# Attention in one global order for TensorE, with turned maxima and denominators moved by transfers and the diagonal cleared by Pool

## The diff under test

- TensorE follows one list for all batches (`ORDER`: s is a slot of the maxima's ring, p a probability unit, v a group with the values). The halves are taken in the order of `HALVES`: the short halves of batches 0 and 1, their long halves, the long halves of batches 2 and 3, and the short ones of these last.
- A probability unit now has two heads in a pair of banks and one exponential for both; two such pairs are used, the maxima's ring has three banks and the values keep one.
- The turned maxima come out on eight partitions, ScalarE copies them once, and transfers bring them into the queries' rows.
- The values carry sixteen columns of ones in place of one, transfers bring the denominators to the heads' rows, and the denominator matmul is gone. The multiplication by the inverse is Pool's, no longer VectorE's.
- The mask matmuls of the probabilities are gone; Pool clears the upper triangle of a diagonal group after the exponential, and the values wait for that. The mask of the maxima's scores stays on TensorE.
- The first pair's output projection, norm and routing are done at steps of that list (`CHAIN_AT`), its elementwise split and the split of the expert weights at others. In the experts, the second pair's chain begins with the last half's denominators.

```diff
-def ring_slots(units):
-    first = sum(u[0] < 4 for u in units)
-    slots, begin = [], []
-    for b in range(BATCH):
-        begin.append(len(slots))
-        own = [("unit", b, i) for i in range(len(units))]
-        own.insert(first + 2, ("turn", b, 0))
-        if b >= 2:
-            own.insert(9, ("den", b - 2, 1))
-            own.insert(5, ("den", b - 2, 0))
-        slots += own + [("turn", b, 1)]
-    return slots, begin + [len(slots)], first
+HALVES = [(0, 0), (1, 0), (0, 1), (1, 1), (2, 1), (3, 1), (2, 0), (3, 0)]
+TURN_LAG = 6
+SPLIT_AT = 52
+DEN_LAG = 9
+CHAIN_AT = {('wo', 0, 0): 34, ('wo', 0, 1): 62, ('var', 0, 0): 66, ('var', 0, 1): 67, ('route', 0, 0): 74, ('back', 0, 0): 86}
+ORDER = ("25s 2p 3s 2p s p s p 2s 2p s v 2s v s p s p s v s p 2s v p s p 2s p 2s p s v p 2s v 2s v 16s 2p s v 2s p 2s p "
+         "2s p 2s p s v s p 2s p v s p 2s v p s p s v p s p 2s p 2s 2p s v 2s v s p s 2p v p 2s v s p s p s v s p 2s p s "
+         "v s p 2s v s p s p 2s v p s p 2s v 2p 2s v p 4s v 5s 2p s v 2s p s p 2s p 2s p 2s v p 2s p s v s p 2s v p 2s p "
+         "s v p s p 3s 3p v 2s v p s p s v s p v s p s p 2s p 2s v 2s p s p 2s v s p 2s v 3p v p v 2p s 2p v p v 2p v 3p "
+         "v p v p v 2p v 4p v p 3v").split()
+def ring_plan(units, groups):
+    halves = {0: [i for i, u in enumerate(units) if u[0] < 4], 1: [i for i, u in enumerate(units) if u[0] >= 4]}
+    line, late = [], []
+    for k, (b, half) in enumerate(HALVES):
+        for i in halves[half]:
+            line.append(("unit", b, i))
+            late = [(lag - 1, t) for lag, t in late]
+            line += [t for lag, t in late if lag <= 0]
+            late = [(lag, t) for lag, t in late if lag > 0]
+        late.append((TURN_LAG, ("turn", k, 0)))
+    line += [t for lag, t in late]
+    steps = [(k, gi) for k, (b, half) in enumerate(HALVES) for gi, g in enumerate(groups) if g[0] == half]
+    last = {k: 2 * n + 1 for n, (k, gi) in enumerate(steps)}
+    dens, side = {}, {}
+    for k in range(len(HALVES) - 1):
+        dens.setdefault(last[k] + DEN_LAG - 1, []).append(k)
+    for name, n in CHAIN_AT.items():
+        side.setdefault(n, []).append(name)
+    slots, until, work, at, values = [], [], [], 0, 0
+    for word in ORDER:
+        for _ in range(int(word[:-1] or 1)):
+            if word[-1] == "p":
+                if until:
+                    until[-1] = len(slots)
+                for slot in side.get(len(until), []):
+                    work.append(("slot", len(slots)))
+                    slots.append(slot)
+                work.append(("prob", len(until)))
+                until.append(0)
+            elif word[-1] == "s":
+                work.append(("slot", len(slots)))
+                slots.append(line[at])
+                at += 1
+            else:
+                work.append(("value", values))
+                values += 1
+    until[-1] = len(slots)
+    return slots, work, until, steps, dens
...
-        masks = sb("masks", [P, 6, P], BF16)
+        masks = sb("masks", [P, 4, P], BF16)
...
-        negmax = sb("negmax", [P, 2, 4, P], F32R)
+        negmax = sb("negmax", [P, 2, 4, HEADS, 2], F32R)
+        placing = sb("placing", [2 * HEADS, 2, HALF], F32R)
...
-        def logit_bank(m):
-            return 4 + m % 3
         def slot_bank(*slot):
-            return (0, 1, 2, 7)[slots.index(slot) % 4]
+            return slots.index(slot) % 3
...
+            def maxima_to_queries(k):
+                b, half = HALVES[k]
+                sp.wait_ge(max_staged, k + 1)
+                for h in range(HEADS):
+                    r = CHAN * (h // 2) + 32
+                    sp.dma_start(cut(QT[r:r + 2, b, h % 2, :], half).bitcast(F32),
+                                 placing[2 * h:2 * h + 2, k % 2, :].bitcast(F32)).then_inc(max_placed[k % 2], 16)
+            def denominators(k):
+                b, half = HALVES[k]
+                sp.wait_ge(o_out, k + 1)
+                if k >= 2:
+                    sp.wait_ge(attn_ready, k - 1)
+                else:
+                    sp.wait_ge(den_blank, 1)
+                for h in range(HEADS):
+                    sp.dma_start(cut(rden, k % 2)[32 * h:32 * h + HD],
+                                 cut(attn_o[b], half)[32 * h + HD:32 * h + 2 * HD]).then_inc(den_in[k % 2], 16)
+            moves = [(-1, maxima_to_queries, 0)]
+            for n in range(NSTEP):
+                moves += [(n, maxima_to_queries, slot[1]) for slot in ring_after.get(n, []) if slot[0] == "turn" and slot[1]]
+                moves += [(n - 3, denominators, k) for k in dens_at.get(n, [])]
+            for n, move, k in sorted(moves, key=lambda m: m[0]):
+                move(k)
+            denominators(LATE)
...
+            def mask_probs(G):
+                pool.wait_ge(probs_ready, 2 * G + 2)
+                at = PT[:, G % 4, :, 0:P]
+                pool.affine_select(at, at, [[0, HEADS], [1, P]], ALU.is_ge, 0.0, base=0, channel_multiplier=-1).then_inc(masked, 1)
...
-            def denominators_log(b, c, bank):
-                n = den_index(b, c)
-                act.wait_ge(den_ready, n + 1)
-                if n >= 2:
-                    act.wait_ge(attn_ready, n - 1)
-                act.activation(cut(rden, n % 2), ps[:, bank, :], ACT.Ln).then_inc(den_log, 1)
-            def denominators_inverse(b, c):
-                n = den_index(b, c)
-                act.wait_ge(den_log, n + 1)
-                act.activation(cut(rden, n % 2), cut(rden, n % 2), ACT.Exp, scale=-1.0).then_inc(rden_ready, 1)
+            def denominators_log(k):
+                act.wait_ge(den_in[k % 2], 16 * HEADS * (k // 2 + 1))
+                act.activation(cut(rden, k % 2), cut(rden, k % 2), ACT.Ln).then_inc(den_log, 1)
+            def denominators_inverse(k):
...
-            def place_max(b, half):
-                act.wait_ge(max_turned, 2 * b + half + 1)
-                bank = slot_bank("turn", b, half)
-                for a in range(HEADS // KV):
-                    for r in (32, 96):
-                        act.activation(cut(QT[r:r + 4, b, a, :], half), ps[r:r + 4, bank, :], ACT.Identity,
-                                       scale=par("head_rows", slice(r, r + 4))[:, a:a + 1]).then_inc(maxima_placed, 1)
...
+            def place_max(k):
+                act.wait_ge(max_turned, k + 1)
+                if k >= 2:
+                    act.wait_ge(max_placed[k % 2], 16 * HEADS * (k // 2))
+                act.activation(placing[:, k % 2, :], ps[0:2 * HEADS, slot_bank("turn", k, 0), :], ACT.Copy).then_inc(max_staged, 1)
...
-                        for g in range(KV):
-                            act.wait_ge(logits_t, 2 * n + g + 1)
-                            act.activation(PT[:, G % 4, 2 * g + a, 0:w], ps[:, logit_bank(2 * n + g), 0:w], ACT.Exp,
-                                           scale=float(HD) ** -0.5).then_inc(probs_ready, 1)
...
+                act.activation(PT[:, G % 4, a::2, 0:w], ps[:, bank:bank + 2, 0:w], ACT.Exp,
+                               scale=float(HD) ** -0.5).then_inc(probs_ready, 1)
...
+                parts = negmax[:, half].rearrange("p j h part -> p part h j")
+                dve.tensor_scalar(parts[:, 0], maxima[:, half], -1.0, None, ALU.mult).then_inc(negmax_ready, 1)
+                dve.wait_ge(negmax_ready, 2 * k + 1)
+                dve.scalar_tensor_tensor(parts[:, 1], maxima[:, half], -1.0, parts[:, 0].bitcast(F32),
+                                         ALU.mult, ALU.subtract).then_inc(negmax_ready, 1)
...
-                if kind == "den":
-                    pe.wait_ge(o_out, 2 * b + i + 1)
-                    one(bank, par("den_sel"), cut(attn_o[b], i)).then_inc(den_ready, 1)
-                    return
...
+                    pe.wait_ge(negmax_ready, 2 * b + 2)
+                    half = HALVES[b][1]
                     for j in range(4):
-                        mm = pe.matmul(ps[:, bank, P * j:P * (j + 1)], negmax[:, i, j].bitcast(F32), par("ident"),
...
-            def prob_unit(b, gi, a):
+            def prob_unit(n):
+                G, a = divmod(n, 2)
+                k, gi = steps[G]
+                b = HALVES[k][0]
                 half, j = groups[gi]
-                n = 2 * (NG * b + gi) + a
-                banks = [logit_bank(2 * n + g) for g in range(KV)]
+                bank = 3 + 2 * (n % 2)
                 t0, t1 = max(HALF * half, P * j), HALF * (half + 1)
                 if n == 0:
                     pe.wait_ge(v_placed, 4)
                 if a == 0 and j == 0:
-                    pe.wait_ge(maxima_placed, 8 * b + 4 * half + 4)
-                diag = t0 == P * j
+                    pe.wait_ge(max_placed[k % 2], 16 * HEADS * (k // 2 + 1))
                 if n >= 2:
-                    pe.wait_ge(probs_ready, 2 * n - 2)
-                for part in range(2 if diag else 0):
-                    for g in range(KV):
-                        if g and not part and n:
```

(211 more changed lines are left out.)

233 lines of the change are left out of this document (73 added, 160 removed).

## The program it belongs to

```python
q = (h @ wq.T).reshape(Bx, Tx, NH, HD).transpose(0, 2, 1, 3)      # 4 x 1024 tokens, 4 heads of 16
k = (h @ wk.T).reshape(Bx, Tx, NKV, HD).transpose(0, 2, 1, 3)     # 2 key heads
v = (h @ wv.T).reshape(Bx, Tx, NKV, HD).transpose(0, 2, 1, 3)
q = q * cos + _rotate_half(q) * sin
k = k * cos + _rotate_half(k) * sin
k = jnp.repeat(k, NREP, axis=1)
v = jnp.repeat(v, NREP, axis=1)
scores = jnp.einsum('bhtd,bhsd->bhts', q, k) / jnp.sqrt(jnp.float32(HD))
scores = jnp.where(causal[None, None], scores, jnp.float32(-1e+30))
att = jax.nn.softmax(scores, axis=-1)
y = jnp.einsum('bhts,bhsd->bhtd', att, v).transpose(0, 2, 1, 3).reshape(Bx, Tx, Cx)
x = x + y @ wo.T
flat = _rmsnorm(x, ln2_w).reshape(-1, Cx)
probs = jax.nn.softmax(flat @ router_w.T, axis=-1)
tp, ti = jax.lax.top_k(probs, TOPK)
...
for e in range(NE):
    hh = jax.nn.silu(flat @ w1[e].T) * (flat @ w3[e].T)
    out = out + weights[:, e:e + 1] * (hh @ w2[e].T)
```

## The kernel as it stood

| | |
|---|---|
| time, median of 3 | 519.32 us (518.74 to 520.34) |
| the profiled execution | 520.91 us, its span 519.0 us |
| TensorE busy over the span | 426.2 us (82%) |
| VectorE busy | 276.8 us (53%) |
| ScalarE busy | 244.1 us (47%) |
| Pool busy | 87.0 us (17%) |
| mean granted TensorE clock | 0.906 |

### Profiler output for the unedited kernel

One profiled execution on the slowest core, in us unless ns is written; L12 is line 12 of the kernel. 1 busy time (PEld: TensorE's weight loads), 2 busy tenths in 40 slices (PEclk: granted clock), 3 DMA queues, 4 the chain that ended last, 5 costly groups with the idle time before them and its releaser, 6 DMA issues.

```text
span 519.0 us, 7683 instructions
## 1 busy us (share of the span) xinstructions
PE 426.2 (82%) x2974; PEld 218.3 (42%) x2974; DVE 276.8 (53%) x474; ACT 244.1 (47%) x455; POOL 87.0 (17%) x64
## 2 busy tenths in 40 slices
PE   2999867547997798888897868888888999999995
PEld 2665321122684454443443423333443444454452
DVE  0014636736765557557547834446675555555552
ACT  0026526057204367696677538774632343333331
POOL 9500000002400000000000214002420321221222
PEclk9999958679855879999979969999998999999998
DMA  8840002000456630000000001676080603300000
GB/s 306 354 164 1 0 0 71 11 1 0 81 96 102 103 85 2 2 1 1 1 1 0 3 1 32 134 172 155 9 165 4 174 11 98 76 4 9 11 0 21
DMA packets 13041, 31.98 MB, mean 62 GB/s; under 512 B 7229, under 2 KB 7485, under 8 KB 12493
## 3 DMA queue, kind: packets, MB, share of 16 engines
q1 hardware_dynamic: 8636, 29.52, 22.6%
q10 hardware_dynamic: 4368, 1.97, 1.4%
HBM read 21.39 MB, written 1.18 MB: 43 GB/s over the span
## 4 chain that ended last, share of the span: by engine, by line
PE 62%; DVE 15%; ACT 15%; issue 5%; DMA 1%; POOL 1%; POOLq 0%; DVEq 0%; SPq 0%; ACTq 0%
PE ps L1308 12%; PE ps L1338 10%; PE ps L1035 9%; PE ps L1225 6%; PE ps L1213 5%; PE ps L1029 5%; PE ps L1187 4%; ACT QT L655 3%; DVE work L998 3%; DVE small L878 3%; ACT early L669 3%; PE ps L1208 2%; PE ps L1168 2%; PE ps L1116 2%; PE ps L1350 2%
## 5 line engine op out<-in xcount | busy, mean ns | idle before, releaser
L878 DVE TENSOR_REDUCE small<-ps 128x1 f32<-128x512 f32 (+3 forms) x160 | 92.1, 631 | 57.6 <-PE ps L1187 56.6
L669 ACT ACTIVATE early<-ps 128x512 f32<-128x512 f32 (+3 forms) x192 | 83.2, 490 | 47.0 <-PE ps L1213 45.7
L704 ACT ACTIVATE early<-ps 128x512 f32<-128x512 f32 x96 | 56.4, 598 | 98.0 <-PE ps L1308 92.5
L1308 PE MATMUL ps<-QT,KT 64*128 64x512 f32 x576 | 85.6, 416 | 13.0 <-DVE work L998 7.4
L998 DVE TENSOR_TENSOR work<-early,ps 128x512 f32<-128x512 f32 x96 | 65.7, 687 | 47.2 <-PE ps L1308 24.9
L1035 PE MATMUL ps<-work,params 128*128 128x512 f32 (+2 forms) x120 | 62.3, 714 | 22.5 <-DVE work L775 12.2
L1308 PEld LDWEIGHTS ps<-QT,KT 64*128 64x128 f32 x576 | 51.5, 186 | 53.6 <-ACT early L704 26.8
L1338 PE MATMUL ps<-work,early 128*64 128x512 f32 x256 | 62.7, 611 | 0.8 <-DVE work L998 0.8
L1213 PE MATMUL ps<-QT,KT 64*128 64x512 f32 (+3 forms) x192 | 52.0, 449 | 7.4 <-ACT QT L655 6.0
L478 POOL TENSOR_TENSOR work<-work 128x512 f32<-128x512 f32 x24 | 30.8, 1282 | 144.6 <-DVE work L986 144.6
L1187 PE MATMUL ps<-KT,QT 64*128 64x512 f32 (+3 forms) x192 | 52.5, 453 | 0.3 <-DVE small L878 0.3
(11 more groups left out here) (132 smaller groups left out, 414.6 us busy)
## 6 DMA issues: line engine op xcount, KB each, us to landing
early<-routing_weights SPq DMA_DIRECT2D x32, 256.0 KB, 6.1
early<-in_x SPq DMA_DIRECT2D x2, 2304.0 KB, 17.7
early<-in_x SPq DMA_DIRECT2D x2, 2048.0 KB, 12.6
QT<-high SPq DMA_DIRECT2D x32, 64.0 KB, 2.4
QT<-high SPq DMA_DIRECT2D x8, 256.0 KB, 4.7
QT<-low SPq DMA_DIRECT2D x8, 256.0 KB, 5.1
work<-in_rope SPq DMA_DIRECT2D x2, 512.0 KB, 4.8
QT<-low SPq DMA_DIRECT2D x16, 64.0 KB, 2.5
```

The source lines that it names most:

```text
L669: act.activation(PT[:, G % 4, 2 * g + a, 0:w], ps[:, logit_bank(2 * n + g), 0:w], ACT.Exp, scale=float(HD) ** -0.5).then_inc(probs_ready, 1)
L704: act.activation(silu1[:, n % 4, :], ps[:, n % 2, :], ACT.Silu).then_inc(silu_ready, 1)
L878: dve.tensor_reduce(dst, src, AX.X, ALU.max).then_inc(maxed, 1)
L1308: return pe.matmul(ps[:, bank, :], w[rows, q, i, :], cut(t[k // 2], k % 2)[rows], start=term == 0, stop=term == 2)
```

## On the chip

Run time went up by 2.5%.

The change made the kernel slower: 531.76 us (529.16 to 534.54), against 519.03 us for the kernel before, a ratio of 1.0252 (1.0182 to 1.0322). The forecast was 491 us, between 475 and 507. In the profiled execution the span went from 519.0 to 532.8 us, by 13.8 us.

What follows compares the result with a forecast made beforehand. TensorE was taken to bound the attention: some 22 us of work off it, some 14 us of idle closed and 8 us added make 28 us off 519.3, so 491 us, between 475 and 507.

Steps and rivals of the forecast that it cites:

- The start: Start of the attention: the first probability waits for 25 score slots and a transfer, about 8 us more TensorE idling.
- The experts: Behind the attention, to 519.0 us: they stay as they are.
- The work off TensorE: Attention: mask and denominator matmuls leave TensorE, some 22 us of work, part of the masks' 20 running under other matmuls.
- The mask matmuls: Attention, probabilities: 24.4 us of summed busy time in 245 pieces, some 20 us of TensorE's order, less where overlapped.
- The denominator matmuls: Attention: seven matmuls of two passes each go, 0.70 us a pass, pipelined, estimated at 7 us off TensorE.
- The idle time closed: Attention: of the 28 us in which TensorE is idle, some 14 us are closed.
- The hole that was to close: Near the attention's end: 3.37 us of turned maxima and 2.39 us of issue on the chain should go.
- Pool as the strongest way to slower: Attention: clearings several times dearer than additions hold up value matmuls, 32 times 1 us, about 523 us; slower 0.08.

## Looking back

### Why the prediction was wrong

The cause of the loss is the place of two sets of transfers in SyncE's order of issue. SyncE issues transfers in the order of its program, and a wait ahead of one holds up all behind it. The change handed the turned maxima from ScalarE to transfers, and put transfers of denominators on the same queue ahead of the experts' tokens. The maxima of the first half lay ready at 163.6 us, and 27 other issues (the stacking of the queries and keys of batches 2 and 3, and the experts' weights), some 0.65 us each, went first: TensorE stood still for 20.6 us. The tokens lay ready at 313.7 us and were issued from 339.8 on, behind the last half's denominators: TensorE stood still for 10.5 us. With only the maxima's transfers issued ahead of those 27 the kernel took 515.8 us, with only the tokens issued ahead of the last halves' denominators 523.4, and with both 505.9, where the change as made took 531.8 and the kernel before 519.0. So 25.9 us were lost to the order of one queue, and without that loss the change is faster than before, at 0.9772 (0.9714 to 0.983).

Point by point, with "the middle" for the time from the first probability to the last value matmul:

- **The start, foretold to cost 8 us for 25 score slots and a transfer: this step failed.** The first probability came 27.3 us later, at 186.9 us and not 159.6. The transfer was priced by itself, and not by what its queue was doing at that moment, though the trace of before had the answer: SyncE issues there almost without a break until 181 us. With the maxima issued first, the first probability came at 163.5 us, 3.9 us after that of before. That was foretold as TensorE idling, but TensorE worked 3.7 us longer ahead of it (121.2 and 117.6 us): 38 matmuls that came later before, and no added idle time.
- **The experts, foretold to stay as they are: this step failed too.** They began 10.5 us after the attention's end and took 3.0 us more. Before, the tokens had a queue that was empty, with no issue from 182 to 321 us; the new denominators filled it with waits for the end of the attention. With the tokens issued ahead, 2.1 us of the gap stayed, for the seventh half's denominators, which then stood behind the tokens. The 3.0 us show up as busy time of TensorE, 163.7 us and 160.3 before, at a granted clock of 0.95 and 0.98, and not as waiting.
- **The work off TensorE, foretold as some 22 us: this step failed, over-sized nearly threefold.** In the middle, TensorE's busy time fell by 12.7 us, from 148.3 to 135.6, but a part of that was only moved ahead of the first probability. Up to the first expert matmul it fell by 6.4 us in the kernel as changed, and by 8.1 us (265.9 to 257.9) with both orders corrected. The mask matmuls were the term most at fault, with a foretold weight of up to 20 us: put back on top of the corrected order, they lengthened the middle by 4.0 us and the kernel by 5.7. Four of them last 0.28 us but let the next matmul start after 0.09 us. The foretold figure came from the length of four on the chain, 0.33 us, times their number, and from a stretch where the granted clock was 0.54; there too the next matmul had started after 0.15 us. The Trainium skill, "TensorE: Matmul & The Clock Gate", in its part on packing small matmuls, says that matmuls on different parts of the array run at the same time. Each mask matmul uses 64 rows, alternately the lower and the upper ones, and the trace agrees: the matmul behind four that last 0.28 us starts 0.09 us after the first of them. The denominator matmuls, foretold as 7 us, were not tried alone: with the masks' 3.8 us and the moved 3.7 us taken from the 11.7 us by which the middle's work fell with both orders corrected, 4.3 us are left for them and all else, at a lower granted clock (0.84, and 0.90 before).
- **The idle time closed, foretold as 14 us: the size came out, the named cause is a part of it.** TensorE's idle time in the middle fell from 28.4 to 14.1 us. The hole that was to close, near the end of the attention, held 6.2 us of it (3.78 and 2.39). The rest came from waits for ScalarE's exponentials, 10.7 us before and 4.1 after, and from other waits for maxima, against some waits that are new; the forecast's account of the idle time named none of these, so the 14 us were in part luck. Which part of the change brought how much was not taken apart. With both orders corrected 10.7 us were closed.
- **Pool as the strongest way to slower: wrong in place.** A clearing of 128x512 took 642 ns, not the 1274 ns of an addition, and no engine waited for one in the kernel as changed; with both orders corrected one wait of 1.5 us for Pool is seen. The way to slower was the order of a queue, which the forecast never looked at.

With both orders corrected, the kernel was still 15 us over the forecast of 491. In its profiled execution, against that of before, TensorE's work up to the first expert matmul fell by 8.1 us (22 foretold), its idle time in the middle by 10.7 (14 foretold), no idle time was added at the start (8 foretold), and the gap behind the attention and the experts cost 1.9 (none foretold): some 16.8 us of gain where 28 were foretold. The over-sized work, 14 us too much, is most of what is missing, and the start, which cost less than foretold, hides a part of it. The middle is 154.3 us long there and not 149.7; in it the stacking of batches 2 and 3 now shares SyncE with the maxima of the next halves, TensorE's waits for the maxima's transfers are 5.5 us and not 3.0, and the granted clock is 0.84, with 0.90 before. What each of the two costs was not taken apart.

### What to carry to other kernels

A hand-off that moves from a compute engine to a transfer is priced with the queue that issues it: read in the trace of before what that queue issues at the time when the data lie ready, and count the issues ahead of it. In an in-order queue a transfer that waits for a late event holds up everything behind it, so transfers go in by the time at which they become ready, not by the part of the program they belong to. And the length of a group of small overlapping matmuls is not their price; the distance to the start of the next one is.

### What the runs showed of the hardware

- SyncE needed 0.63 us or so for each issue of a transfer, of 64 KB as of 4 KB: six of 64 KB took 3.76 us, and the maxima of one half, in four of 4 KB, took 2.54 us of the queue. The tokens' issues, of 256 KB, took 0.6 to 1.3 us each. The last of the first maxima's transfers landed 3.9 us after its issue, that of the third half's 1.7 us after. The Trainium skill, "DMA: Bandwidth & Descriptors", among its rules for kernel authors, says that spreading transfers over several issuing engines saves only the sequencer's issue time; here that time was what TensorE waited for, by the 17.5 us of 27 issues. Issuing from another engine was not tried.
- Pool cleared the triangle of 128x512 elements in 642 ns, and added tiles of that size in 1274 ns.
- In the 20.6 us in which TensorE stood, its granted clock was 0.50, the lower of its two levels (1.2 of 2.4 GHz). Over the middle it was 0.85 after and 0.90 before, and with the mask matmuls back 0.88 beside 0.84 without them. What the lower clock cost was not taken apart.
